# Layer 6 of a fused eight-layer kernel: the padding mask is added to the scores by TensorE through an identity

**Trace summary.** How to read it: one execution, slowest core, us unless ns; L and a number is a source line. 1 busy time by engine, 2 the same in 40 slices (tenths; PEclk the granted TensorE clock), 3 DMA queues, 4 the chain that set the end, 5 groups by cost and what they waited for, 6 DMA issues and landing times.

```text
span 1533.6 us, 26446 instructions
## 1 busy us (share of the span) xinstructions
PE 1393.0 (91%) x8788; PEld 1129.2 (74%) x8788; DVE 805.6 (53%) x2147; ACT 756.1 (49%) x1622; POOL 124.2 (8%) x115
## 2 busy tenths in 40 slices
PE   6987899999999987899979888999999998888999
PEld 5685567777898765679947756677779887566898
DVE  4693544554434747753357825445543456476532
ACT  2752455555543454554447425555554434545443
POOL 1042000000000002000011410000000100020000
PEclk9999999999999999999989999999999999999999
DMA  5002000000002000000000020000000020000000
GB/s 199 1 1 111 1 1 1 1 2 1 1 1 93 18 1 1 6 1 15 1 16 1 1 110 1 1 2 1 1 1 2 1 111 1 1 1 1 1 8 8
DMA packets 4038, 27.88 MB, mean 18 GB/s; under 512 B 1054, under 2 KB 1344, under 8 KB 2880
## 3 DMA queue, kind: packets, MB, share of 16 engines
q1 hardware_dynamic: 3184, 22.55, 3.7%
q10 hardware_dynamic: 720, 3.59, 0.6%
HBM read 25.09 MB, written 1.05 MB: 17 GB/s over the span
## 4 chain that ended last, share of the span: by engine, by line
issue 69%; PE 18%; DVE 7%; POOL 3%; ACT 2%; DMA 0%; DVEq 0%; SPq 0%; POOLq 0%; ACTq 0%
PE psum L659 16%; DVE nmax L1345 2%; DVE rsum L1354 1%; POOL rs L1201 1%; PE psum L693 1%; POOL arenaD L1216 1%; ACT arenaB L994 1%; POOL x L1228 1%; DVE arenaA L1572 1%; ACT arenaA L994 1%; DVE xn L1300 1%; DVE psum L1341 0%; DMA mask<-in_mask_dram 0%; DVE x L1377 0%; DVE arenaA L1570 0%
## 5 line engine op out<-in xcount | busy, mean ns | idle before, releaser
L659 PEld LDWEIGHTS psum<-moe,arenaA 128*128 128x128 f32 x2048 | 239.2, 194 | 8.3 <-issue 1.9
L659 PE MATMUL psum<-moe,arenaA 128*128 128x128 f32 x2048 | 241.6, 277 | 2.2 <-DVE gt L1454 1.4
L994 ACT ACTIVATE arenaB<-psum 128x512 f32<-128x512 f32 x448 | 168.2, 428 | 115.7 <-PE psum L693 114.9
L659 PE MATMUL psum<-arenaD,arenaB 128*128 128x128 f32 (+2 forms) x1440 | 190.8, 281 | 13.2 <-ACT arenaB L994 12.6
L994 ACT ACTIVATE arenaA<-psum,vec 128x512 f32<-128x512 f32 (+1 forms) x208 | 125.3, 613 | 156.6 <-PE psum L659 156.4
L659 PEld LDWEIGHTS psum<-arenaD,arenaB 128*128 128x128 f32 (+1 forms) x1440 | 173.7, 193 | 25.6 <-issue 11.2
L1425 DVE CUSTOM_DVE_ANT_0 probs<-psum,shift 128x589 f32<-128x589 f32 x128 | 98.7, 771 | 166.5 <-PE psum L659 164.4
L994 ACT ACTIVATE probs<-probs,nmax 128x589 f32<-128x589 f32 x128 | 100.8, 787 | 170.9 <-DVEq L1428 170.9
L1402 DVE SCALAR_TENSOR_TENSOR x<-psum,gt,x 128x128 f32<-128x128 f32 x256 | 72.0, 344 | 213.7 <-PE psum L659 213.7
L693 PE MATMUL psum<-w_first,probs 128*128 128x128 f32 (+2 forms) x1120 | 160.6, 274 | 8.1 <-POOL probs L1240 3.1
L659 PE MATMUL psum<-parts 128*128 128x512 f32 x672 | 166.4, 397 | 0.0
(11 more groups left out here) (200 smaller groups left out, 1767.6 us busy)
## 6 DMA issues: line engine op xcount, KB each, us to landing
moe<-in_w_moe_dram SPq DMA_DIRECT2D x4, 4096.0 KB, 12.8
moe<-in_w_folds_dram SPq DMA_DIRECT2D x3, 1024.0 KB, 9.7
w_l<-in_w_l_dram ACTq DMA_DIRECT2D x1, 1372.0 KB, 12.7
x<-in_x_dram SPq DMA_DIRECT2D x4, 256.0 KB, 4.0
out_dram<-x SPq DMA_DIRECT2D x4, 256.0 KB, 2.1
w_rest<-in_w_rest_dram ACTq DMA_DIRECT2D x1, 768.0 KB, 8.9
w_first<-in_w_first_dram ACTq DMA_DIRECT2D x1, 596.0 KB, 5.3
w_second<-in_w_second_dram ACTq DMA_DIRECT2D x1, 512.0 KB, 6.6
```

The source lines that it names most:

```text
L659: return nc.tensor.matmul(out, lhsT, rhs, start=start, stop=stop, skip_group_check=shared)
L994: return nc.scalar.activation(out, in_, func, **kw)
```

**Starting point.**

- time, median of 3 runs: 1539.65 us (1536.65 to 1540.21)
- profiled execution, its own time: 1535.79 us
- its span in the profile: 1533.6 us
- granted TensorE clock, mean: 0.978
- TensorE matmuls busy: 1393.0 us (91%)
- VectorE busy: 805.6 us (53%)
- ScalarE busy: 756.1 us (49%)
- layer 6's attention, first pass, 594 to 654 us: TensorE, VectorE, ScalarE busy: 48.38, 47.88, 30.73 us of 60
- granted clock in that stretch: 0.95

**Reference program.**

```python
def _L3_xattn_ref(q, k, v, mask, ...):
    Q = _split_heads(q @ wq_w.T + wq_b)
    K = _split_heads(k @ wk_w.T + wk_b)
    V = _split_heads(v @ wv_w.T + wv_b)
    scores = jnp.einsum('bhqd,bhkd->bhqk', Q, K) * scale
    scores = jnp.where(mask == 0, -1000000000.0, scores)
    attn = jax.nn.softmax(scores, axis=-1)
    out = jnp.einsum('bhqk,bhkd->bhqd', attn, V)
    return merge_heads(out) @ wo_w.T + wo_b

x = x + jnp.tanh(g_xattn[3]) * _L3_xattn_ref(_layernorm(x), ctx, ctx, mask, ...)
```

**Modification.** A tile `barred` holds the mask four times over for each tile of queries, as 0 or -2^100, and `ident_r` a copy of the identity, both in the single-pass float type. In layer 6 each score product is followed by a second product, identity times `barred`, into the same PSUM columns. The predicated copies go, and no unit takes the way by heads: each has one subtraction and one exponential.

```diff
-NEG = -1e9
+NEG = -float(2 ** 100)
...
-        low = sb("low", [128, 1])
+        barred = sb("barred", [128, NT, 4 * KEYS], mybir.dt.float32r)
+        ident_r = sb("ident_r", [128, 128], mybir.dt.float32r)
...
         def by_head(l, k):
-            return l == 6 and k % 2 == 1
+            return False
...
                         last = mm(slot(i, 4 * KEYS, at=512 * r), rot[s][:, 0, t * 128:(t + 1) * 128],
-                                  kbd[s][:, h:h + 4, :].rearrange("p j k -> p (j k)"))
+                                  kbd[s][:, h:h + 4, :].rearrange("p j k -> p (j k)"), stop=l == 4)
+                        if l == 6:
+                            last = mm(slot(i, 4 * KEYS, at=512 * r), ident_r[:, :], barred[:, t, :], start=False)
...
             def less_max(l, s, hf, t, i, k):
                 dve.wait_ge(*filled[i].at("sc", l, s, hf, t))
                 sc = scores_of(i).rearrange("p r (j k) -> p r j k", j=4)
-                if l == 6:
-
-                    m = mask[:, t * KEYS:(t + 1) * KEYS]
-                    dve.sem_inc(held_dve.sem, 1)
-                    for r in range(2):
-                        last = v.copy_predicated(
-                            sc[:, r, :, :], m.unsqueeze(1).broadcast_to([128, 4, KEYS]),
-                            low[:, 0:1].unsqueeze(2).broadcast_to([128, 4, KEYS]))
-                    link(last)
...
-            v.memset(low[:], NEG).then_inc(consts_ready.sem, 1)
             v.memset(arenaB[:], 0.0).then_inc(consts_ready.sem, 1)
             dve.wait_ge(loaded_small.sem, 16 * NSMALL)
-            v.tensor_scalar(mask[:], mask[:], 0, None, ALU.is_equal).then_inc(consts_ready.sem, 1)
+            v.tensor_scalar(barred[:, :, :].rearrange("p t (j k) -> p t j k", j=4),
+                            mask[:, :].rearrange("p (t k) -> p t k", t=NT).unsqueeze(2).broadcast_to([128, NT, 4, KEYS]),
+                            0, NEG, ALU.is_equal, ALU.mult).then_inc(consts_ready.sem, 1)
+            need(dve, "ident")
+            v.tensor_scalar(ident_r[:], ident, 1.0, None, ALU.mult).then_inc(consts_ready.sem, 1)
```

**Forecast.** A TensorE-VectorE loop bounds layer 6's attention, TensorE afterwards. Steady pairs, first six units and end, 2 us each, give 5 to 6 us per pass, 11 us for two, against 1.5 us setup: 1530 us, range 1522 to 1538.

**After the run.** New time over old: 0.9866, so faster.

The kernel after takes 1517.63 us (median of 4 runs, 1514.04 to 1520.46), the kernel before 1538.72 us in the same comparison: ratio 0.9866, 95% interval 0.9842 to 0.9890. The profiled execution took 1514.04 us.

What follows compares the result with a forecast made beforehand.

Steps and rivals of the forecast that it cites:

- The loop of the two engines: Steady part of layer 6's attention: TensorE and VectorE wait for each other, 1.36 and 1.24 us per pair of 7.11 us.
- 1.2 us less of VectorE work per pair: VectorE's loop part: two pairs of copies (about 0.98 us each) go, one subtraction (0.80 us) comes, per pair of units.
- The new pair: Layer 6's steady pair becomes TensorE's: layer 4's 5.97 us plus 0.6 us gives 6.6 us, 0.5 us less.
- the full price of four mask matmuls: TensorE, each pair: four added single-pass matmuls of 308 columns at 0.15 us by columns, 0.6 us together.
- The first six units: Start of layer 6's attention, VectorE busy without a gap: given 2 us of gain per pass.
- The end: End of layer 6's attention: shorter VectorE part lessens TensorE's 2.31 us wait, perhaps the slow stretch; about 2 us per pass.
- The setup: Before the first pass: the wider mask and the copied identity add about 1.5 us.
- the steady part: Units 6 to 14 of layer 6, four pairs each 0.5 us shorter: 2 us gained per pass.
- The way to a slower result: Weight loads not hidden behind mask matmuls: 0.4 us each, pair 7.6 us, whole 1545 us; chance of slower 0.05.

**Why the direction was right and the size half of what came.**

**Main cause.** The predicated copies stood in VectorE's in-order list, ahead of the scaling of an older unit's head values, and TensorE's next step in its own list, the turn (transpose) of those heads, waited for that. Before, a pair of units (a unit is 128 queries by 8 heads; the loop repeats every two) took 7.11 us with a wait of TensorE of 1.01 us in it (1.36 us the first time), as long as the two copies of one unit; after, it takes 6.26 us and TensorE waits for nothing. Taking only the copies out of the kernel before (with no mask at all) gave 1510.97 us against 1536.92; putting the mask through TensorE and leaving the eight exponentials as they were gave 1520.14 us; going to one exponential and keeping the copies gave 1542.80 us, slower. And with the copies replaced by additions on scratch data of nearly their length (0.87 for 0.98 us per unit) the kernel took 1536.44 us. So the length of VectorE's part ahead of the scaled heads set the time, and the eight exponentials on ScalarE cost little. Of a pair's two units only one has its copies in that part: shortening them by 0.11 us per unit shortened the pair by 0.12 us, and a subtraction of 0.80 us added for the other unit left it at 7.16 us, against 7.11.

The Trainium skill, "Perfetto Trace Analysis", section "Optimizing Scalar/DVE Operations", says that where ScalarE or VectorE aren't saturated but cause bubbles on other engines, breaking up their instructions may let work be completed sooner. This trace has such bubbles: VectorE was busy 48.28 of 61 us in this attention, less than TensorE's 49.38, and TensorE waited for it. No run here breaks an instruction up; the gain came from taking work out.

**The loop of the two engines** was named rightly by the prediction, and so was TensorE as the one that sets the pair afterwards. Its 1.2 us less of VectorE work per pair (two units' copies out, one subtraction in) is the change of the busy time and not of the loop, where one unit's copies (1.02 us) went; the forecast sum doesn't use it.

**The new pair was put at 6.6 us; it is 6.26 us.** This step failed: it added the full price of four mask matmuls, 0.6 us, to the 5.97 us that a pair takes in layer 4. The price was right: 0.14 us each by the growth of the scores (1.32 against 1.04 us per unit). The Trainium skill, "TensorE: Matmul & The Clock Gate", section "Back-to-back issue gap", gives for an isolated matmul at the full clock a gap of the columns over 2.4 GHz, plus 2.5 ns; by it 308 columns would take 0.13 us, an estimate, and this trace is near it with 0.14. What was wrong is that the 5.97 us is not all TensorE's work. Some 0.3 us of it is a gap at the turn of the heads: without masks the next matmul starts 0.32 to 0.46 us after the turn, with masks 0.11 us. What that gap waits for is not shown. The four matmuls fill it, so 0.56 us of work adds 0.29 us per pair. Four pairs gave 4 x 0.85 = 3.4 us in the first pass, not 2, and 4.6 in the second, where a fall of the clock went as well.

**The first six units were given 2 us; they gave 4.1 and 4.6.** This is the step that failed by most: the term was not worked out, though the trace of the kernel before allowed it. VectorE is busy almost without a gap there, and nearly every us that it saves is saved. From unit 0's maximum to unit 5's five pairs of copies go (5 x 1.01 us between starts) and two subtractions come (2 x 0.83), 3.4 us; measured 15.62 to 12.31 us, 3.3. The rest comes between units 5 and 6 and, in the second pass, from the clock. The converse holds too: with the copies kept and the two subtractions added, unit 0 to 5 grew by 1.6 us, to 17.2.

**The end was given 2 us per pass; unit 14 to 15 gave 2.3 and 0.8.** The difference between the passes is the clock. Before, TensorE's granted clock fell three times in this attention: in the first pass during the wait of 2.31 us at its end, in the second right behind a wait of 2.67 us among the first six units, and again 1.7 us after a wait of 1.36 us in the first steady pair. Waits of the same 2.67 and 1.36 us in the first pass were followed by no fall (clock 1.00), so the length of a wait doesn't tell it. Rows of before, in the columns of the engines' busy times and the clock:

```profile
649.40:654.60 5.20, 5.20 (x22) 4.38 (x21) 2.22 (x5) 1.57 (x3) 0.00 (x0) 0.50 0.01 2
...
1358.00:1360.00 2.00, 2.00 (x7) 1.47 (x6) 1.93 (x5) 0.36 (x2) 0.19 (x1) 0.50 0.00 0
...
1377.00:1382.00 5.00, 5.00 (x27) 4.29 (x27) 2.25 (x6) 2.73 (x11) 0.00 (x0) 0.66 0.02 3
```

The first two stretches are wholly at 0.50, the lower of the two levels (1.2 GHz). The scores behind the wait at the end were busy for 2.26 us, where they are for 1.20 us at the full clock. Unit 14 to 15 took 7.32 us in the pass with the fall there and 5.83 in the other, unit 7 to 8 took 4.96 and 3.60, unit 3 to 4 took 2.64 and 2.10: the falls cost 1.5, 1.4 and 0.5 us. After, the clock is 1.00 through both attentions. So some 3.4 of the 19 us are the clock's, an estimate from these differences. This rests on one profile each; no run held the clock fixed.

**The setup was charged with 1.5 us and cost nothing.** VectorE did take 0.7 us more (the mask's tile 0.80 us for 0.32, the identity 0.22), but TensorE's first matmul waited for the transfer of the weights, and 112 us into the span the two traces are still within 0.1 us of each other. Before:

```profile
11.05 8.26 PE L659 MATMUL psum<-moe 64*128 64x128 f32 x64 [11.05 <-DMA moe<-in_w_folds_dram]
```

and after:

```profile
11.09 8.33 PE L660 MATMUL psum<-moe 64*128 64x128 f32 x64 [11.09 <-DMA moe<-in_w_folds_dram]
```

**The sum.** Forecast: 2 + 2 + 2 us per pass, put at 11 us for both, less 1.5 once, some 10 us. Measured in the two traces: 8.7 in the first six units of both passes, 8.0 in the steady part, 3.2 between the last two units, less 0.8 behind them, 19.1 in all, and 2.3 us elsewhere. The mechanism was right and its terms were mis-sized: the first six units (8.7 us for 4) and the steady part (8.0 for 4) came to twice their forecast, the end (3.2 for 4) to less, and the setup's 1.5 us were not paid.

**The way to a slower result**, mask matmuls at 0.4 us each because weight loads show, did not come: the start of a mask matmul to that of the next score matmul is 0.37 us with the tail of the score product in it, and the four together added 0.29 us per pair.

**What to carry to other kernels.**

Where two engines wait for each other in one loop, both with a busy share below the span, each us taken out of the in-order part that the other waits for is a us of the loop, until one engine has no waits left. What stands in the list where its own engine waits anyway counts for nothing: the copies of one unit in two were worth 1.1 us of the pair (7.11 to 5.98 us without any), and a subtraction put into the other unit cost next to nothing per pair (7.16 us). Read the floor from a stretch that lacks the work, and look in it for gaps that the new work can fill before adding its full price. A term for a stretch where an engine has hardly any idle time can be summed closely from its rows (3.4 us by the sum, 3.3 measured): don't give it a round number by feel. Test the halves of a change alone, as one half here (the single exponential, with the copies kept) made the kernel some 6 us slower by itself.

**What the runs showed of the hardware.**

Adding a mask to 128 x 308 scores by a single-pass product with the identity lengthens TensorE's scores by 0.14 us (1.32 us for two products with their masks, 1.04 without). The float32 score product ahead of it has two records in the trace, of 0.26 us each (1.04 us for four), nearly twice as much for each. Two of VectorE's predicated copies of 308 columns in PSUM took 0.98 us, two additions of 308 columns in SBUF 0.87.
